# Interaction walked map by map with unit vectors stored beside its result; last stage at full width on three engines, three chunks interleaved

**Trace summary.** The page is one execution under the profiler, slowest core; times in us unless marked ns, Lnnn a source line. Parts: engine busy times, 40 slices in busy tenths (PEclk is TensorE's granted clock), DMA queues, the critical chain, the costliest instruction groups (busy, mean ns, idle before and its releaser), DMA issues. The chain is left out here.

```text
span 3343.9 us, 39915 instructions
## 1 busy us (share of the span) xinstructions
PE 3000.6 (90%) x13404; PEld 2458.2 (74%) x13404; DVE 1644.6 (49%) x1778; ACT 1086.3 (32%) x1339; POOL 1211.5 (36%) x529
## 2 busy tenths in 40 slices
PE   8999999999999999997999999996999993466667
PEld 7888787787888788785888888884788882344545
DVE  2145345112135445212555555554555555999993
ACT  2123324222122423312333333334435342234332
POOL 4444444344444444443300000001333333556551
PEclk9999999999999999998999999997999996788889
DMA  4222344543222244444222112123233324100100
GB/s 148 97 95 94 100 139 141 174 150 114 94 95 100 95 138 132 145 144 176 64 75 75 63 53 67 56 76 113 90 117 107 119 82 160 38 33 30 38 13 1
DMA packets 195500, 321.04 MB, mean 96 GB/s; under 512 B 13297, under 2 KB 134129, under 8 KB 187762
## 3 DMA queue, kind: packets, MB, share of 16 engines
q1 hardware_dynamic: 194418, 320.23, 28.7%
q0 software_dynamic: 1024, 0.07, 0.1%
HBM read 251.04 MB, written 69.21 MB: 96 GB/s over the span
## 5 line engine op out<-in xcount | busy, mean ns | idle before, releaser
L205 POOL TENSOR_TENSOR w_lo<-raw,w_hi 128x1024 fp32r<-128x1024 f32 x272 | 674.9, 2481 | 850.9 <-ACT w_hi L221 850.9
L415 PE MATMUL acc<-act_hi,w_hi 128*128 128x512 f32 x1664 | 652.9, 392 | 30.0 <-DVE act_lo L377 14.0
L416 PE MATMUL acc<-act_lo,w_hi 128*128 128x512 f32 x1664 | 649.6, 390 | 0.0
L417 PE MATMUL acc<-act_hi,w_lo 128*128 128x512 f32 x1664 | 649.5, 390 | 0.0
L221 ACT ACTIVATE w_hi<-raw 128x1024 fp32r<-128x1024 f32 x272 | 288.0, 1059 | 948.2 <-PE acc L417 936.2
L415 PEld LDWEIGHTS acc<-act_hi,w_hi 128*128 128x128 f32 x1664 | 313.8, 189 | 101.2 <-issue 16.4
L417 PEld LDWEIGHTS acc<-act_hi,w_lo 128*128 128x128 f32 x1664 | 313.7, 189 | 65.9
L416 PEld LDWEIGHTS acc<-act_lo,w_hi 128*128 128x128 f32 x1664 | 313.9, 189 | 65.4 <-issue 1.0
L620 POOL TENSOR_TENSOR pt<-w_t,mask 128x2048 f32<-128x2048 f32 x16 | 58.4, 3647 | 619.5 <-DVE w_t L800 619.5
L1674 PE MATMUL turn_r<-ident,z 128*128 128x128 f32 x256 | 57.5, 415 | 194.1 <-DVE z L1607 194.1
L325 DVE TENSOR_SCALAR stage<-acc,bias 128x512 fp32r<-128x512 f32 x64 | 47.8, 746 | 366.0 <-PE acc L417 365.6
(11 more groups left out here) (204 smaller groups left out, 5538.3 us busy)
## 6 DMA issues: line engine op xcount, KB each, us to landing
raw<-in_enc_w SPq DMA_DIRECT2D x272, 512.0 KB, 3.2
s_scratch<-stage SPq DMA_DIRECT2D x128, 256.0 KB, 4.2
s_hi<-s_scratch SPq DMA_DIRECT2D x16, 1024.0 KB, 4.8
s_lo<-s_scratch SPq DMA_DIRECT2D x16, 1024.0 KB, 6.8
o_scratch<-o_out SPq DMA_DIRECT2D x64, 256.0 KB, 3.7
maps<-in_int_w SPq DMA_DIRECT2D x16, 1024.0 KB, 6.7
z_scratch<-z_out SPq DMA_DIRECT2D x32, 512.0 KB
z<-z_scratch SPq DMA_DIRECT2D x32, 512.0 KB, 4.5
```

Source lines behind the costliest of these rows:

```text
L205: pool.tensor_tensor(dst, raw[:, u, :], hi.bitcast(F32), ALU.subtract).then_inc(lo_done, 1)
L415: pe.matmul(acc[u][:, :], wh, hi[:, kk, :], start=kk == 0, stop=False)
L416: pe.matmul(acc[u][:, :], wh, lo[:, kk, :], start=False, stop=False)
L417: last = pe.matmul(acc[u][:, :], wl, hi[:, kk, :], start=False, stop=kk == KT - 1)
```

**Starting point.**

| What | Value |
| --- | --- |
| time, median of 3 runs (range) | 3346.8 us (3345.73 to 3347.91) |
| span of the profiled execution | 3343.9 us |
| PE busy | 3000.6 us (90%) |
| DVE busy | 1644.6 us (49%) |
| ACT busy | 1086.3 us (32%) |
| POOL busy | 1211.5 us (36%) |
| DMA | 321.04 MB, 96 GB/s over the span |

**Computes.**

```python
# interaction: per map n (N = 4) complex D x D matrices, D = 512
R = einsum('bnd,ned->bne', attn_r, int_Wr) - einsum('bnd,ned->bne', attn_i, int_Wi)
I = einsum('bnd,ned->bne', attn_r, int_Wi) + einsum('bnd,ned->bne', attn_i, int_Wr)
# last stage: cosines of the phase differences of all pairs (i, j)
phase = arctan2(Ii * Rj - Ri * Ij, Ri * Rj + Ii * Ij)
f = cos(phase) * strength[..., None]
sup_r = einsum('bijd,bjd->bd', f, R); sup_i = einsum('bijd,bjd->bd', f, I)
sup_r, sup_i = sup_r / norm, sup_i / norm
mr = sup_r @ Mr.T - sup_i @ Mi.T; mi = sup_r @ Mi.T + sup_i @ Mr.T
amp = sqrt(mr ** 2 + mi ** 2)
z = gelu(layernorm(amp @ post_W.T + post_b))
h = relu(concat([z, r_x]) @ W_top1 + b_top1)
y = relu(h @ W_top2 + b_top2) @ W_top3
```

**Change tried.**

`interact` is unrolled over units in the order map, then half, so that a map is loaded, combined and split once for both halves. Each 128 rows of z are squared, and from them come the inverse root of the squared length and a flag for zero vectors; z, the unit vectors `u` and the flags `f` are stored. `finish` loads all three, at full width. GpSimd's cosine passes go to VectorE. The loops over chunks are unrolled; in each round TensorE works on chunk c (sums, measurement), c - 1 (amplitude) and c - 2 (the layers behind). `ssp` moves into one PSUM tensor with `h2p` and `yp`. The kernel is built with `dynamic_dma_scratch_size=2048`.

```diff
 def interact(...)
+        units = [(2 * n + h, n, h) for n in range(N) for h in range(HALVES)]
-            def store(h, n, k, m):
-                sp.wait_ge(S["z_set"], 2 * BT * k + 2 * m + 2 + BASE)
...
+            def store(n, h, t):
+                c, b = h * BT + t % BT, t % 2
+                sp.wait_ge(unit_set, t + 1)
+                sp.dma_start(z_dram[c, :, :, n, :], z_out[:, b, :, :]).then_inc(out_stored[b], 16)
+                sp.dma_start(u_dram[c, :, :, n, :], u_out[:, b, :, :]).then_inc(out_stored[b], 16)
+                sp.dma_start(f_dram[c, :, n, :], f_out[:, b, :]).then_inc(out_stored[b], 16)
...
+            def first_term(t):
+                b = t % 2
+                act.wait_ge(k_done, t + 1)
+                wait(act, out_stored[b], 48 * (t // 2))
+                act.activation(z_out[:, b, 0, :], kps[b][0][:, :], ACT.Copy).then_inc(k1_out, 1)
+            def squares(t):
...
+            def roots(t):
...
+                act.activation(root[:, :], f_out[:, b, :], ACT.Sqrt, bias=least[:, 0:1]).then_inc(root_set, 1)
+                act.wait_ge(root_set, 2 * t + 1)
+                act.activation(f_out[:, b, :], f_out[:, b, :], ACT.Relu, scale=-1 / LEAST,
+                               bias=ones[:, 0:1]).then_inc(root_set, 1)
...
+            def to_unit(t):
+                b = t % 2
+                dve.wait_ge(root_set, 2 * t + 2)
+                dve.reciprocal(root[:, :], root[:, :]).then_inc(root_inverse, 1)
+                dve.wait_ge(root_inverse, t + 1)
+                dve.tensor_tensor(u_out[:, b], z_out[:, b], root[:, :].unsqueeze(1).broadcast_to([P, 2, D]),
+                                  ALU.mult).then_inc(unit_set, 1)
...
 def finish(...)
 # SyncE
+            load_unit(0)
+            load_z(0)
+            for r in range(2):
+                sp.dma_start(mw[:, r, :], meas_w[r]).then_inc(meas_in, 16)
+            load_unit(1)
+            load_z(1)
+            sp.dma_start(pw[:, :], post_w).then_inc(post_in, 16)
+            sp.dma_start(bias[:, :, :], post_b.partition_broadcast(P)).then_inc(post_in, 16)
...
 # ScalarE
+            act.wait_ge(post_in, 48)
+            act.wait_ge(top_in, TOP_IN)
+            for c in range(CH + 2):
+                if c < CH:
+                    first_coefficients(c)
+                if 2 <= c:
+                    variance_root(c - 2)
+                if 1 <= c <= CH:
+                    amp_root(c - 1)
+                if c < CH:
+                    keep_turned(c)
+                if 1 <= c <= CH:
+                    keep_amp(c - 1)
+                if 2 <= c:
+                    gelu(c - 2)
+                    relu1(c - 2)
+                    relu2(c - 2)
+                if 2 <= c:
+                    keep_y(c - 2)
+                if c < CH:
+                    measured_squares(c)
 # VectorE: cosines() now does all five passes, over [P, 6, D]
+            dve.wait_ge(post_in, 48)
+            cosines(0)
+            for c in range(CH + 2):
+                if c + 1 < CH:
+                    cosines(c + 1)
+                if 2 <= c:
+                    statistics(c - 2)
+                if c < CH:
+                    sums(c)
+                if 2 <= c:
+                    normalize(c - 2)
+                if 1 <= c <= CH:
+                    amplitude(c - 1)
 # TensorE
+            for c in range(CH + 2):
+                if c < CH:
+                    turn_sup(c)
+                if 1 <= c <= CH:
+                    turn_amp(c - 1)
+                if 2 <= c:
+                    turn_y(c - 2)
+                if 1 <= c <= CH:
+                    post(c - 1)
+                if 2 <= c:
+                    top1(c - 2)
+                if c < CH:
+                    measure(c, 0, 0)
+                    measure(c, 0, 1)
+                if 2 <= c:
+                    top2(c - 2, min(c, CH))
+                if c < CH:
+                    measure(c, 1, 0)
+                if 2 <= c:
+                    top3(c - 2)
+                if c < CH:
+                    measure(c, 1, 1)
+                    norm(c)
```

More of the change, by code:

```diff
@@ L968, in sem, with wait @@
             return sems.enter_context(nc.semaphore(name))
+        def wait(engine, semaphore, count):
+            if count > 0:
+                engine.wait_ge(semaphore, count)
         wo_hi = sb("wo_hi", [P, 2, MAT], F32R)
@@ L1050, in _ @@
[L1050 to L1055, removed]
+            for k, n, h in units:
+                if k + 1 < UNITS:
+                    _, n1, h1 = units[k + 1]
+                    sp.wait_ge(o_hi_done, 2 * k + 2)
+                    sp.wait_ge(o_lo_done, 2 * k + 2)
+                    load_o(n1, h1, 0, o_raw, o_in)
+                    if h == 0 and n + 1 < N:
+                        sp.wait_ge(m_lo_pool, 2 * n + 2)
+                        sp.wait_ge(m_lo_dve, 2 * n + 2)
+                        for r in range(2):
+                            load_w(n + 1, r)
+                    sp.wait_ge(o_hi_done, 2 * k + 3)
+                    sp.wait_ge(o_lo_done, 2 * k + 3)
+                    load_o(n1, h1, 1, o_raw, o_in)
+                for m in range(BT):
+                    store(n, h, BT * k + m)
@@ L1075, in _ @@
[L1075 to L1079, removed]
+                                   o_hi[:, r].rearrange("p a b -> p (a b)").bitcast(F32), ALU.subtract).then_inc(o_lo_done, 1)
+            for k, n, h in units:
+                if h == 0:
+                    low_m(n)
+                if k + 1 < UNITS:
+                    for r in range(2):
+                        low_o(k + 1, r)
@@ L1126, in unit @@
[L1126 to L1138, removed]
+                                   bias=wo_b[:, r, j:j + 1]).then_inc(a_raw_set, 1)
@@ L1144, in _ @@
             act.wait_ge(small_in, 16)
+            act.wait_ge(made, 1)
             act.wait_ge(wo_lo_done, 2)
-            with act.Fori(0, UNITS - 1) as k:
-                unit(k, False)
-            unit(UNITS - 1, True)
+            for k, n, h in units:
+                t = BT * k
+                if h == 0:
+                    high_m(n, 0)
+                project(k, 0)
+                if k:
+                    roots(t - 1)
+                project(k, 1)
+                if h == 0:
+                    high_m(n, 1)
+                project(k, 2)
+                if h == 0:
+                    high_m(n, 2)
+                project(k, 3)
+                first_term(t)
+                first_term(t + 1)
+                squares(t)
+                squares(t + 1)
+                roots(t)
+                if k + 1 < UNITS:
+                    high_o(k + 1, 0, 2 * k + 2)
+                first_term(t + 2)
+                roots(t + 1)
+                squares(t + 2)
+                if k + 1 < UNITS:
+                    high_o(k + 1, 1, 2 * k + 3)
+                first_term(t + 3)
+                roots(t + 2)
+                squares(t + 3)
@@ L1151, in _, with combine @@
+            roots(BT * UNITS - 1)
         @block.vector
         def _(dve):
-            def combine(k):
+            def combine(n):
                 for r in range(2):
[L1155 to L1159, removed]
+                    dve.wait_ge(w_in[r], 16 * (n + 1))
+                wait(dve, m_lo_dve, 2 * n)
+                dve.tensor_tensor(maps[:, 2, :], maps[:, 1, :], maps[:, 0, :], ALU.subtract).then_inc(difference, 1)
+                dve.wait_ge(difference, n + 1)
+                dve.tensor_tensor(maps[:, 1, :], maps[:, 1, :], maps[:, 0, :], ALU.add).then_inc(summed, 1)
@@ L1161, in low_a @@
             def low_a(k, j):
[L1162 to L1165, removed]
+                dve.wait_ge(a_raw_set, 2 * DT * k + 2 * j + 2)
+                dve.tensor_tensor(a_raw[:, 0, :], a_raw[:, 1, :], a_raw[:, 2, :], ALU.add).then_inc(a_sum_set, 1)
@@ L1178, in unit @@
[L1178 to L1193 removed]
+                                      ALU.subtract).then_inc(a_lo_done, 1)
@@ new lines, in low_m, with keep_z @@
+            def low_m(n):
+                dve.wait_ge(m_hi_done, 3 * n + 3)
+                for i in range(2):
+                    cols = slice(i * MAT // 2, (i + 1) * MAT // 2)
+                    dve.tensor_tensor(m_lo[:, 2, cols], maps[:, 2, cols], m_hi[:, 2, cols].bitcast(F32),
+                                      ALU.subtract).then_inc(m_lo_dve, 1)
+            def keep_z(t):
+                b = t % 2
+                dve.wait_ge(k1_out, t + 1)
+                dve.tensor_tensor(z_out[:, b, 1, :], z_out[:, b, 0, :], kps[b][2][:, :], ALU.add).then_inc(z_set, 1)
+                dve.wait_ge(z_set, 2 * t + 1)
+                dve.tensor_tensor(z_out[:, b, 0, :], z_out[:, b, 0, :], kps[b][1][:, :], ALU.subtract).then_inc(z_set, 1)
@@ L1207, in _ @@
             low_first_o(1, first_o_i)
-            dve.wait_ge(S["o_lo_done"], 2 + BASE)
+            dve.wait_ge(o_lo_done, 2)
             combine(0)
-            with dve.Fori(0, UNITS - 1) as k:
-                unit(k, False)
```

(251 more changed lines are left out.)

484 lines of the change are left out of this document (157 added, 327 removed).

**Estimate beforehand.** TensorE was taken to bound the interaction (unchanged) and, replacing VectorE, the last stage: 91, two short chunks 82, five of 51, last 39, drain 41, sum 508 against 559 us. Expected 3298 us, between 3268 and 3335; faster 0.86.

**Outcome.** Slower: a run takes 3.8% more time than it did.

The changed kernel takes 3473.56 us (median of 4 runs, 3473.19 to 3475.99); the kernel before, timed beside it, 3346.6 us. The ratio is 1.0382 (95% interval 1.0368 to 1.0397): 127 us slower, where 49 us faster had been forecast.

What follows compares the result with a forecast made beforehand.

Steps and rivals of the forecast that it cites:

- Which have room: Interaction: ScalarE (44.88 of 100 us busy) and VectorE (58.25) can take the added work, about 21 us of VectorE per map and half.
- so nothing changes there: Interaction: TensorE, busy 98.37 of 100 us, stays the limit; only the tail after the last product grows, by some 8 us.
- Slack of some 5 us: Interaction: read from the order of the waits, some 5 us of room before TensorE would stall.
- The strongest way to end slower: Interaction: new stores hold both output buffers, TensorE waits 8 us in each of eight units, 3362 us; slower in all 0.08.
- The last stage: After the interaction: VectorE no longer limits, TensorE does; 508 us against 559 before, so 51 less.
- the start: Last stage before the first turn: tail, biases behind 13.9 MB (37 us), two cosines; 91 us.
- the rest: Last stage after the start: two short chunks 82 us, five of 51, the last 39, drain 41.
- The mechanism: Last stage, per chunk: VectorE about 32 us, TensorE matmuls about 36.4, idle about 10, another 4; a period of 51 us.
- the chain first coefficients, sums, product: Last stage, per chunk: 1.2 + 3 + 5.5 + 2.3 us, less the norm's 1.8, leaves TensorE idle about 10 us.

**Why the prediction was wrong: the interaction, not the last stage.**

**The measured outcome.** The time rose by 127 us because the interaction became 174 us longer, and the last stage only 46 us shorter. The main cause is where the new unit-vector arithmetic stands. It fills no engine (of the 558 us from 2400 us to the end of the interaction, VectorE was busy 335 and ScalarE 207), but a z buffer now stays taken until squares, root, reciprocal, product and three stores are through, and ScalarE, which works strictly in order, stands still at the next write of that buffer, with the splits and projected values that TensorE needs behind it. TensorE was idle 139 us of these 558, where it had been idle 6 of 385. With four buffers instead of two, and the same instructions otherwise (to make room, three of the projection's four matrices are left out, with as many matmuls as before), the kernel took 3352.34 us instead of 3473.56, and 109 of the 174 us were gone. With the split of the next unit's input also put ahead of the first write of a buffer, as it was before the change, it took 3330.15 us, and 41.5 of the 174 were left. Those fell too, to -4.2, when the arithmetic was left out with that order kept, though with two buffers again (3272.08 us; unit vectors and flags not made, z stored in their places). How the 174 us divide depends on the order of the steps: the early split alone, with two buffers, gave 52 us.

**"Which have room", "so nothing changes there".** The prediction gave the added squares, roots, reciprocals and products to ScalarE and VectorE, busy 44.88 and 58.25 of 100 us before, and put their cost to the interaction at nothing. This step failed: the interaction lost 174 us. It judged added work by busy shares. Room in the sum isn't room in a queue: in one unit ScalarE stood 16.8 and 11.5 us at two writes of a buffer, waiting for stores, while it was far from full. The Trainium skill, Perfetto Trace Analysis, section Optimization Strategy, says that the same gap repeating on the engine that should be full can mean too few buffers; the run with four buffers agrees, with 121 us less.

**"Slack of some 5 us" by the order of the waits.** The prediction allowed the new work some 5 us before TensorE would stall. This is the term behind the nothing, and it was wrong; the prediction gives no sum for it, so how it came to 5 us stays open. The runs show a deficit. In the interaction before, TensorE did 430 matmuls in 98.37 us, 229 ns each, though each shows about 390 ns, since they overlap. A product of 128 rows (36 matmuls) takes 8.1 us; in one unit after the change the ring from one store to the next write of a buffer took 16.4 us. When only the order was changed, so that the second unit vector came ahead of the third z, that ring was broken, and the kernel took 3405.25 us instead of 3473.56.

**The strongest way to end slower.** It named the right mechanism: the new stores hold the two output buffers, so that TensorE waits in each of eight units. It did not name the late split, and its size was off: 8 us of waiting per unit had been given, and 174 / 8 = 22 us came, some 17 of them waits and 5 matmuls that took longer at a lower granted clock. Its chance, 0.08 in all for slower, was far too low; it rested on the slack above.

**The last stage** came out close, in part by luck. The time from the last interaction matmul to the end was given as 508 us and was 512.8, but the start was 18 us too short and the rest 13 us too long. The first turn came after 109 us instead of 91. Of these, 30.0 us pass before the first load of the stage (2988.62 - 2958.6), where it had been 5.6 (2790.62 - 2785.0): the unit vectors of the last rows and their stores add 24 us, where 8 had been forecast. With the arithmetic left out the first turn came after 87. The mechanism held: a chunk was put at 51 us and took 50.0 (3246.78 - 3196.75); the chain first coefficients, sums, product was to leave TensorE idle about 10 us and left 10.27; VectorE was put at 32 us a chunk and was busy 30.1. A coefficient step over 512 elements took 747 ns, where one over 256 with GpSimd at work beside it had taken 1467.

**What to carry to other kernels.**

Before work is hung onto the way between a result and its store, follow one buffer round: from its write, through all that reads it, to the landing of the store that frees it, and compare that with the time the bottleneck engine needs per buffer. Take that engine's rate from instructions counted in a window, not from the durations of single ones. And in an in-order queue, put what the bottleneck waits for next ahead of what may wait for a buffer; busy shares show neither.

**What the runs showed of the hardware.**

VectorE's product of z and the inverse root, with both inputs in SBUF, took 1.23 us alone and 5.20 us where GpSimd's subtraction had started 0.4 us earlier: it ended at 2489.75, 1.07 us after GpSimd's (2484.18 + 4.50). Another, started inside a GpSimd subtraction (2462.46 to 2468.92), took 2.25 us and ended 1.08 us after it. The reciprocal, with one input, took 3.34 to 3.36 us in all 32 cases; one ran from 2464.37 to 2467.71 inside that GpSimd subtraction.

```profile
2467.75 2.25 DVE L1242 TENSOR_TENSOR u_out<-z_out,root 128x1024 f32<-128x1024 f32 x1
...
2512.89 1.23 DVE L1242 TENSOR_TENSOR u_out<-z_out,root 128x1024 f32<-128x1024 f32 x1
```

This agrees with the Trainium skill, SBUF — State Buffer, section Who interferes with whom: an instruction of VectorE with two SBUF inputs contends with a GpSimd instruction that reads SBUF, and the later one is blocked wholly.

TensorE's waits cost more than their length. The granted clock was 1.00 in the interaction before (2400 to 2785 us) and 0.87 after (2400 to 2958). Behind one wait of 12.55 us it was 0.50 (2409.67 to 2414 us), the lower of the clock's two levels, 1.2 GHz, and the matmuls of a projection showed 0.63 us each; 15 us later they showed 0.39, and the clock was 1.00 (2.4 GHz, 2425 to 2444 us).

```profile
2409.67 0.77 PE L1288 MATMUL wops<-o_hi,wo_hi 128*128 128x512 f32 x1 [12.55 <-issue]
2410.24 0.63 PE L1289 MATMUL wops<-o_lo,wo_hi 128*128 128x512 f32 x1
...
2424.87 0.39 PE L1290 MATMUL wops<-o_hi,wo_lo 128*128 128x512 f32 x1
```
